# One tile of edges of each block fetched by single-row transfers from two other queues

## What was changed

In blocks 1 to 47 tile 27, of batch 6, is no longer gathered by GpSimd. Its 128 node numbers are loaded to SBUF, read from there into registers eight at a time, and each row is fetched by a transfer of its own: 80 from SyncE's queue in two halves, 48 from ScalarE's queue in six parts. The rows go to one of two new places behind `msgs`, for the next block. SyncE's first half lies between the y store and the x load.

```diff
+    OWN, OWN_BATCH = 27, 6
+    SYNC_ROWS, OWN_REGS = 80, 8
...
-        MSGS = TB * SLOT // 2
+        MSGS = (TB + 2) * SLOT // 2
...
+        own_row = [ring[0:1, MSGS + KEPT * SW + v * P:MSGS + KEPT * SW + (v + 1) * P].bitcast(I32) for v in range(2)]
...
+        def own_index(b):
+
+            return src[bass.ds((b * TB + OWN) * P, P)].rearrange("(a n) -> a n", a=1)
+
+        def read_rows(eng, engine, b, v, p0, p1):
+
+            for p in range(p0, p1, OWN_REGS):
+                nodes = nc.values_load_multi_w_load_instructions(
+                    own_row[v][0:1, p:p + OWN_REGS], engines=[engine], min_val=0, max_val=N - 1,
+                    skip_runtime_bounds_check_because="src holds node numbers")[1]
+                for i, node in enumerate(nodes):
+                    eng.dma_start(msgs[p + i:p + i + 1, TB + v, 0:PARTS * D], xn_table[bass.ds(node, 1), :])\
+                        .then_inc(s[f"own_rows{v}"], 16)
...
+            def own_tile(b, u, part):
+
+                if isinstance(b, int) and b + 1 > NB - 2:
+                    return
+                if part == 0:
+                    sp.wait_ge(s["own_index"], 16 * (b + 1))
+                    wait(sp, s["batch_used"], NBT * (b - 1) + OWN_BATCH + 1)
+                    sp.sem_inc(s["waits_taken"], 1)
+                half = SYNC_ROWS // 2
+                read_rows(sp, mybir.EngineType.SP, b + 1, 1 - u, part * half, (part + 1) * half)
+                if part == 1 and not (isinstance(b, int) and b + 2 > NB - 2):
+                    sp.dma_start(own_row[u], own_index(b + 2)).then_inc(s["own_index"], 16)
...
                     block_io(sp, y_rows, yr, d, s["y_stored"], True)
+                own_tile(b, u, 0)
                 if not (isinstance(b, int) and b >= NB - 1):
                     sp.wait_ge(s["based"], b + 1)
                     block_io(sp, x, xr, b + 1, s["xr_loaded"], False)
+                own_tile(b, u, 1)
...
                     for k in batch_tiles(b, q):
+                        if is_own(b, k):
+                            continue
                         pool.indirect_dma_start(
...
+                def own_part(n):
+                    if isinstance(b, int) and b + 1 > NB - 2:
+                        return
+                    if n == 0:
+                        act.wait_ge(s["own_index"], 16 * (b + 1))
+                        act.sem_inc(s["waits_taken"], 1)
+                    step = (P - SYNC_ROWS) // 6
+                    read_rows(act, mybir.EngineType.Activation, b + 1, 1 - u, SYNC_ROWS + n * step, SYNC_ROWS + (n + 1) * step)
...
                 take_strip(b, -1, u)
+                own_part(0)
                 if not first:
                     scale_sums(b - 1, 1 - u)
                 numbers(2)
+                own_part(1)
                 take_strip(b, 0, u)
                 if not first:
                     rectified(b - 1)
                 block_xnT(b)
                 block_queries(b)
+                own_part(2)
                 if not first:
                     block_y(b - 1)
                 numbers(3, 4)
+                own_part(3)
                 take_strip(b, 1, u)
                 if not first:
                     block_yT(b - 1)
+                own_part(4)
                 numbers(5, 6, 7)
+                own_part(5)
                 take_strip(b, 2, u)
...
+                        if is_own(b, k):
+                            pe.wait_ge(s[f"own_rows{u}"], 8 * P * (b + (1 if u else 0)))
+                        at_k = TB + u if is_own(b, k) else k
+                        mm(pa[:, t % 2, 0:D], oh[:, slot, :], msgs[:, at_k, 0:D], start=begins, stop=False, skip_group_check=True)
+                        ins = mm(pa[:, t % 2, 0:D + 1], oh[:, slot, :], msgs[:, at_k, D:2 * D + 1], start=False, stop=ends,
                                  skip_group_check=True)
```

More of the change, by code:

```diff
@@ L69, in build_layer @@
     AHEAD = NBT
+    OWN, OWN_BATCH = 27, 6
+    SYNC_ROWS, OWN_REGS = 80, 8
+    assert BATCH[OWN_BATCH][0] <= OWN < BATCH[OWN_BATCH][1] and LAST > OWN
     PARTS = 2
@@ L142, in build_layer @@
         SLOT = PARTS * D + 2
-        MSGS = TB * SLOT // 2
+        MSGS = (TB + 2) * SLOT // 2
         msgs = ring[:, 0:MSGS].bitcast(F16).rearrange("p (k r) -> p k r", r=SLOT)
         strips = ring[:, MSGS:MSGS + KEPT * SW].rearrange("p (n d) -> p n d", d=SW)
-        assert MSGS + KEPT * SW <= RING
+        own_row = [ring[0:1, MSGS + KEPT * SW + v * P:MSGS + KEPT * SW + (v + 1) * P].bitcast(I32) for v in range(2)]
+        assert MSGS + KEPT * SW + 2 * P <= RING
         oh = ohh[:, :].rearrange("p (k w) -> p k w", w=WIN)
@@ L244, in build_layer @@
             idx_ready gathered0 gathered1 gathered2 gathered3 gathered4 gathered5
-            gathered6 gathered7 oh_ready batch_used strip_taken halves_added strips_scaled agg_made agg_taken ones_set
+            gathered6 gathered7 oh_ready batch_used strip_taken halves_added strips_scaled agg_made agg_taken
             xr_loaded xn2_ready xt2_turned xt2_ready q_made eq_made phq_made nrm_made nrm_eps nrm_rec qhat_made
-            cnt_max cnt_rec based o_made rl_made x1_made d_bn d_mv d_rstd d_stats
+            own_index own_rows0 own_rows1 cnt_max cnt_rec based o_made rl_made x1_made d_bn d_mv d_rstd d_stats
             y_made yt_turned yt_ready x1_stored y_stored
@@ L323, in batch_gathers, with is_own @@
             k0, k1 = BATCH[q]
+            own = 1 if q == OWN_BATCH else 0
             if isinstance(b, int) and b == NB - 1:
-                return 16 * ((k1 - k0) * b + len(batch_tiles(b, q)))
-            return 16 * (k1 - k0) * (b + 1)
+                return 16 * ((k1 - k0 - own) * b + len(batch_tiles(b, q)) + own)
+            return 16 * (k1 - k0 - own) * b + 16 * (k1 - k0)
+        def is_own(b, k):
+            return k == OWN and not (isinstance(b, int) and b in (0, NB - 1))
+        def own_index(b):
[8 more added lines that the diff above has]
+                        .then_inc(s[f"own_rows{v}"], 16)
         def is_int(v, n):
@@ L387, in build_layer @@
             reached += COVER[-1][2]
+        assert OWN not in [k for k, _, _ in COVER]
         SPLITS = 2 * PARTS - 1
@@ L551, in _ @@
             block_io(sp, x, xr, 0, s["xr_loaded"], False)
+            for u in range(2):
+                sp.wait_ge(s[f"xn_stored{u}"], quad_dmas(NQ - u, u))
+            sp.dma_start(own_row[1], own_index(1)).then_inc(s["own_index"], 16)
+            def own_tile(b, u, part):
[9 more added lines that the diff above has]
+                    sp.dma_start(own_row[u], own_index(b + 2)).then_inc(s["own_index"], 16)
             def stage3(b, u):
@@ L563, in stage3 @@
                     block_io(sp, x, xr, b + 1, s["xr_loaded"], False)
+                own_tile(b, u, 1)
             over_blocks(sp, stage3)
+            sp.wait_ge(s["own_index"], 16 * (NB - 1))
             sp.wait_ge(s["picked"], 1)
@@ L719, in _ @@
             if_general(act, None)
+            for u in range(2):
+                act.wait_ge(s[f"xn_stored{u}"], quad_dmas(NQ - u, u))
             def block_tiles(d):
@@ L1089, in stage3 @@
                         if is_int(b, 0) and k == 0:
-                            pe.wait_ge(s["ones_set"], 1)
-                        mm(pa[:, t % 2, 0:D], oh[:, slot, :], msgs[:, k, 0:D], start=begins, stop=False, skip_group_check=True)
-                        ins = mm(pa[:, t % 2, 0:D + 1], oh[:, slot, :], msgs[:, k, D:2 * D + 1], start=False, stop=ends,
+                            pe.wait_ge(s["iota_placed"], 1)
+                        if is_own(b, k):
[3 more added lines that the diff above has]
+                        ins = mm(pa[:, t % 2, 0:D + 1], oh[:, slot, :], msgs[:, at_k, D:2 * D + 1], start=False, stop=ends,
                                  skip_group_check=True)
@@ L1332, in _ @@
             dve.wait_ge(s["xn_stored1"], quad_dmas(NQ - 1, 1))
-            V.memset(msgs[:, :, PARTS * D:SLOT], 1.0).then_inc(s["ones_set"], 1)
+            V.memset(msgs[:, :, PARTS * D:SLOT], 1.0)
             V.tensor_copy(pc[:, 0, 0:WIN + STRIP], iota_f[:, :]).then_inc(s["iota_placed"], 1)
```

## The program it belongs to

```python
def _layernorm(x, axis=-1, eps=1e-05):
    m = jnp.mean(x, axis=axis, keepdims=True)
    v = jnp.var(x, axis=axis, keepdims=True)
    return (x - m) / jnp.sqrt(v + eps)

def _mean_aggregate(x, edge_index, num_nodes):
    src, dst = (edge_index[0], edge_index[1])
    msgs = x[src]
    summed = jax.ops.segment_sum(msgs, dst, num_segments=num_nodes)
    counts = jax.ops.segment_sum(jnp.ones((edge_index.shape[1],), x.dtype), dst, num_segments=num_nodes)
    return summed / jnp.maximum(counts, 1.0)[:, None]

# _L0_gnn_ref, on the normalised x; the edges are sorted by dst
agg = _mean_aggregate(x, edge_index, x.shape[0])
out = agg @ W_l.T + b_l
out = out + x @ W_r.T
out = jax.nn.relu(out)
return out + h                  # h = x

# reference
xn = _layernorm(x, axis=-1)
x = x + _L0_gnn_ref(xn, ...) + _L0_mix_ref(xn[None], ...)[0]
x = x + _L0_ffn_ref(_layernorm(x, axis=-1)[None], ...)[0]
```

## The kernel as it stood

| | before |
|---|---|
| time, median of 3 runs | 2959.19 us (2956.25 to 2960.61) |
| the profiled execution's own time | 2958.02 us |
| its span | 2956.5 us |
| PE busy | 2196.6 us (74%) |
| POOL busy | 1660.0 us (56%) |
| DVE busy | 1442.8 us (49%) |
| ACT busy | 898.7 us (30%) |
| POOL's line 638 in the chain that ended last | 48% of the span |
| "issue" in that chain | 17% |

### Its profile

One profiled execution on the slowest core, in us unless ns is written; L12 is line 12 of the kernel. 1 busy time (PEld: TensorE's weight loads), 2 busy tenths in 40 slices (PEclk: granted clock), 3 DMA queues, 4 the chain that ended last, 5 costly groups with the idle time before them and its releaser, 6 DMA issues.

```text
span 2956.5 us, 37166 instructions
## 1 busy us (share of the span) xinstructions
PE 2196.6 (74%) x10858; PEld 1638.7 (55%) x10858; DVE 1442.8 (49%) x3363; ACT 898.7 (30%) x2104; POOL 1660.0 (56%) x1705
## 2 busy tenths in 40 slices
PE   7997667667656666766766766666676779999998
PEld 6775444445444444444444444444444469999997
DVE  7884433433443343344344334433433357777777
ACT  4552221221212212122121212221221145656565
POOL 2226777777777777777777777777777500000000
PEclk9998787776877777787777777777777789999999
DMA  5333444444444444344444444444444322222222
GB/s 151 111 118 99 124 121 123 121 125 117 125 121 122 120 122 125 116 125 122 120 122 121 126 117 121 124 121 121 121 125 119 99 81 71 64 64 85 64 64 66
DMA packets 192237, 327.00 MB, mean 111 GB/s; under 512 B 32703, under 2 KB 138216, under 8 KB 192200
## 3 DMA queue, kind: packets, MB, share of 16 engines
q0 software_dynamic: 80160, 219.14, 25.9%
q1 hardware_dynamic: 111624, 107.01, 11.4%
q10 hardware_dynamic: 416, 0.39, 0.1%
HBM read 275.21 MB, written 51.20 MB: 110 GB/s over the span
## 4 chain that ended last, share of the span: by engine, by line
POOL 48%; PE 24%; issue 17%; DVE 6%; DMA 2%; ACT 2%; POOLq 1%; DVEq 0%; SPq 0%; ACTq 0%
POOL ring L638 48%; PE pd L1136 9%; PE pa L1121 5%; PE pc L1121 5%; DMA ring<-xn_table,idxb 2%; PE pd L998 1%; ACT yT L651 1%; DVE bst L1184 1%; DVE yT L1222 1%; DVE nv L1206 1%; PE pa L1091 1%; PE pd L1007 1%; PE pa L1092 1%; DVE mv L1189 0%; DVE nh L1210 0%
## 5 line engine op out<-in xcount | busy, mean ns | idle before, releaser
L638 POOL DMA_INDIRECT ring<-xn_table,idxb x1661 | 1598.7, 963 | 511.2 <-issue 498.7
L1091 PE MATMUL pa<-ring,ohh 128*128 128x256 f16 x1661 | 508.5, 323 | 667.0 <-DMA ring<-xn_table,idxb 639.9
L1091 PEld LDWEIGHTS pa<-ring,ohh 128*128 128x128 f16 x1661 | 188.4, 113 | 812.9 <-issue 525.6
L1092 PE MATMUL pa<-ring,ohh 128*128 128x257 f16 x1661 | 514.3, 327 | 0.0
L1345 DVE TENSOR_TENSOR ohh<-pc,edges 128x512 f16<-128x512 f32 (+1 forms) x391 | 272.9, 719 | 200.2 <-PE pa L1092 191.5
L1136 PE MATMUL pd<-parts 128*128 128x256 f32 (+1 forms) x1568 | 312.2, 282 | 1.8 <-DVE parts L1523 1.8
L998 PE MATMUL pd<-mats,work 128*128 128x256 f32 x784 | 286.8, 502 | 1.8 <-DVE work L1371 1.7
L1136 PEld LDWEIGHTS pd<-parts 128*128 128x128 f32 (+1 forms) x1568 | 253.1, 188 | 10.3 <-DVE parts L1523 2.4
L737 ACT ACTIVATE ring<-pa 128x257 f32<-128x257 f32 x196 | 74.0, 378 | 596.3 <-PE pa L1092 596.2
L998 PEld LDWEIGHTS pd<-mats,work 128*128 128x128 f32 x784 | 180.5, 255 | 134.8 <-issue 104.7
L1092 PEld LDWEIGHTS pa<-ring,ohh 128*128 128x128 f16 x1661 | 189.0, 114 | 93.0 <-issue 30.1
(11 more groups left out here) (197 smaller groups left out, 3662.1 us busy)
## 6 DMA issues: line engine op xcount, KB each, us to landing
ring<-xn_table,idxb POOLq DMA_INDIRECT x1661, 2.8
yT<-in_x SPq DMA_DIRECT2D x24, 512.0 KB, 4.0
xn_table<-ring SPq DMA_DIRECT2D x24, 512.0 KB, 4.8
work<-in_x SPq DMA_DIRECT2D x48, 256.0 KB
x_rows<-work SPq DMA_DIRECT2D x48, 256.0 KB
y_rows<-work SPq DMA_DIRECT2D x48, 256.0 KB
work<-y_rows SPq DMA_DIRECT2D x24, 512.0 KB, 4.4
work<-x_rows SPq DMA_DIRECT2D x24, 512.0 KB, 4.0
```

What stands on the lines that cost most here:

```text
L638: pool.indirect_dma_start(out=msgs[:, k, 0:PARTS * D], out_offset=None, in_=xn_table[:, :], in_offset=bass.IndirectOffsetOnAxis(ap=idxb[:, ...
L1091: mm(pa[:, t % 2, 0:D], oh[:, slot, :], msgs[:, k, 0:D], start=begins, stop=False, skip_group_check=True)
L1092: ins = mm(pa[:, t % 2, 0:D + 1], oh[:, slot, :], msgs[:, k, D:2 * D + 1], start=False, stop=ends, skip_group_check=True)
```

## On the chip

The edit cost 32.8% of the run time.

The kernel with the single-row transfers takes 3927.59 us (median of 8 runs, 3925.6 to 3934.34) against 2958.7 us for the kernel before (8 runs beside it): a ratio of 1.328, 95% interval 1.3265 to 1.3294. That is 968.9 us more, or 20.6 us for each of the 47 blocks. The prediction was 3075 us; the side was right, the size far off.

A forecast was written before the change was run, and what follows sets the result against it. The prediction took the loop y store, rows, x load, normalisation, y as the bound: 0.4 + 20 + 2.8 + 18.4 + 8 - 4 = 45.6 us, 2.7 us over the old block, 127 us in 47 blocks. It gave 3075 us, range 2898 to 3210.

The forecast's parts named there:

- The gain: GpSimd's queue in the block loop: one gather of 1.263 us fewer in each of 47 blocks, at most 59 us.
- The price of a row: Single-row transfers on SyncE and ScalarE: 0.5 us a row with register loads, between 0.38 and 0.6.
- The loop that closes a block: Block loop: y store, rows, x load, normalisation, y close in 45.6 us, 2.7 us over the old block.
- The loop that was forecast: Same loop, y store to y: 0.4 + 20 + 2.8 + 18.4 + 8 - 4 = 45.6 us.
- 8 for rows: ScalarE between first work on x and y: 16 of up to 24 rows counted as visible, 8 us.
- 4 absorbed: ScalarE between first work on x and y: 4 us of the old waiting taken as absorbed.
- Two sums of the forecast: SyncE's 80 rows plus three block transfers, about 41.5 us a block; and the predicted total, 3075 us.
- The rows ahead of the x load: SyncE issues 40 rows, 20 us, between y store and x load, where 19 us lay before.
- The bet on cheap rows: Rows at 0.4 us or less: loop about 40 us, GpSimd keeps the pace, about 2902 us; chance of faster 0.40.

## Afterwards

### Why the direction was right and the size wrong

**The main cause.** The kernel with one tile of each block fetched by single rows takes 968.9 us more because a load of 512 bytes, the node numbers for the next such tile, stands at the end of SyncE's program for the block, behind its 80 row transfers, while ScalarE, whose first eight row transfers wait for these numbers, needs it at the start of the next block, ahead of the scaling of the sums. ScalarE then stands still for 19 us in each block (from 2045.8 to 2064.9 us in one block of the trace), TensorE waits for the scaled sums (1214.6 us in 34 blocks, 35.7 us each, against 17.8 us each with the load moved), its products for the tiles come late, and GpSimd waits for room. With that one load moved ahead of the rows and nothing else changed, the kernel took 3118.1 us, 166.9 us over the kernel before (2951.2 us beside it) instead of 968.9: 802 of the 969 us are this wait.

**The gain: right.** The forecast took 47 gathers of 1.263 us, 59 us, as the most that could be won. With all the rows and their waits left out the kernel took 2895.9 us against 2951.2, a gain of 55.3 us.

**The price of a row: right.** It was estimated at 0.5 us, with the register loads, from transfers late in the kernel before that start 0.50 to 0.61 us after one another. Forty rows took 20.2 us on SyncE. On ScalarE eight took 3.15 us and their register load 0.72 us, 0.48 us each. The chain of the kernel after shows what is in it (L349 is the row transfer, L345 the load of eight registers):

```profile
2023.02 0.23 SPq L349
2023.24 0.04 issue
2023.29 0.04 SPq L349
2023.32 0.04 issue
2023.42 0.23 SPq L349
...
2024.52 0.80 SPq L345
```

A transfer is 0.23 us, the steps around it bring the spacing to 0.40 us, and a load of eight registers costs 0.80 us, 0.1 us a row. The Trainium skill, DMA: Bandwidth & Descriptors, section "Issuing engines are not separate DMA queues", says that issuing from several engines saves only the sequencer's time to start a transfer, usually small beside the transfer itself. For one transfer the trace agrees: the load of the node numbers held SyncE's queue for 0.23 us and landed 1.20 us after its issue began. But 40 transfers in a row hold the queue for 20 us, and what stands behind them waits that long.

**The loop that closes a block: the step that failed.** The forecast built one loop: y store, first 40 rows, x load, normalisation, ScalarE's work with its rows, y, closing in 45.6 us. A second, longer path runs beside it: x load, second 40 rows, load of the node numbers, ScalarE's first part. The forecast left it out because it counted ScalarE's rows only as time to issue (0.5 us each) and not as work with a wait of its own. By the rows of the kernel after, the sum of this path is 1.9 (y store to first row) + 20.2 + 0.2 + 1.3 + 19.9 + 0.2 + 2.2 (load and registers) + 18.8 (ScalarE's first row to the next y store) = 64.7 us, just what the timeline shows from y store to y store. Both loops share their beginning and their end; the longer one counts, and it is 18 us longer than the 46.7 us in which a block of the kernel with the moved load closed.

**The loop that was forecast: real, but its size came out partly by luck.** The direction does not hang on the overlooked path: with the load of the numbers moved, the kernel still lost 3.6 us a block, where 2.7 had been forecast. With SyncE's second 40 rows left out and the load behind the x load, so that only the forecast loop was left, the y stores lay 45.7 us apart on average. Its terms were off in opposite ways. In one block of that kernel the first row came 2.0 us after the y store, not 0.4; the rows took 20.1 us; the normalisation began 3.1 us after the x load, not 2.8; and from there to the y store it was 19.3 us, not 22.4 (18.4, plus 8 for rows, less 4 absorbed). ScalarE's 24 rows lengthened that stretch by 1 us instead of 4. Two sums of the forecast are also off by a little: 80 rows and three transfers of 0.4 us make 41.2 us, not 41.5, and 127 us on top of 2959 make 3086, not 3075.

**The rows ahead of the x load: right in kind.** The forecast counted the 40 rows between y store and x load as part of the loop. With 40 SyncE rows and 48 ScalarE rows sent in both cases, and zeros in place of the other 40, the 40 ahead of the x load gave 3045.7 us, and behind it 2894.2 us. In neither does ScalarE wait long for the numbers, whose load stands right behind the x load in the first kernel and ahead of it in the second. The latter kernel is no slower than one that sends no rows at all (2895.9 us).

**The bet on cheap rows.** The forecast's way to a faster kernel was a row of 0.4 us or less. No run made rows cheaper. But at 0.5 us a row the kernel with 88 rows, SyncE's 40 of them behind the x load, reached 2894.2 us, so the order within the queue was the nearer lever; that kernel leaves out 40 rows that the result needs, and whether all 128 find room in some order was not tried.

### What to carry to other kernels

When an engine's queue takes over slow issue work, list for every wait in the new code which instruction signals it and what stands ahead of that instruction in its own queue; here one small load at the end of a queue, needed at the start of the next turn, cost 802 us. A prefetch that others wait for belongs ahead of bulk work in the queue, and bulk work belongs behind a load that opens the next turn: 88 rows a block cost 150 us against none sent, or nothing, by the place of 40 of them. The place ahead of the rows has a price too: the moved load puts off the first row by some 0.5 us a block. A wait on an in-order engine also holds back what stands behind it and needs none of the data, so the idle time shows at an innocent instruction: the scaling of the sums needed no row.

### What the runs showed of the hardware beyond what was expected

A single-row transfer of 1 KB at a register's address took 0.23 us of issue on SyncE and came 0.40 us after the one before; in the kernel after a load of eight registers took 0.79 us on SyncE and 0.72 us on ScalarE (medians of 470 and 282). Eight rows took 3.15 us on ScalarE, without their register load.

At the turn of its loop over two blocks, whose body holds 160 row transfers, SyncE let 4 to 4.5 us pass between the last row and the next store in the kernel with the moved load, against 0.2 us where the loop does not turn. With 88 rows a block, SyncE's 40 of them behind the x load, it was 2.9 to 3.3 us against 0.2 us.

88 row transfers a block beside 33 gathers did not slow the gathers: 956 ns each, against 961 ns with no rows at all, and 2894.2 us in total against 2895.9.

The granted clock of TensorE, as a mean from 800 to 2200 us, was 0.76 before, 0.68 in the slow kernel, 0.75 with the load moved, 0.78 with 88 rows left and 0.80 with none. All of these means lie between its two levels, 1.2 GHz (0.5) and 2.4 GHz (1). TensorE was busy for 516 of these 1400 us in the slow kernel and for 942 before. Neither in the slow kernel nor in the one with 88 rows does the chain put the block stage's time on TensorE's products first: it is SyncE's queue in the one and GpSimd in the other.
